# A batched category product with residual: an earlier first bias add, a new order of ScalarE's copies, and first loads from two queues

**Profiler page.** How to read it: one execution, slowest core, us unless ns; L and a number is a source line. 1 busy time by engine, 2 the same in 40 slices (tenths; PEclk the granted TensorE clock), 3 DMA queues, 4 the chain that set the end, 5 groups by cost and what they waited for, 6 DMA issues and landing times.

```text
span 55.8 us, 1798 instructions
## 1 busy us (share of the span) xinstructions
PE 44.6 (80%) x599; PEld 26.8 (48%) x599; DVE 30.1 (54%) x82; ACT 24.3 (44%) x37; POOL 2.1 (4%) x14
## 2 busy tenths in 40 slices
PE   0002992999859899989999999999999999999400
PEld 0001931542624566466664765665476657565000
DVE  1944947400866967095628906885864487046400
ACT  0090060000199105977680893089929914900000
POOL 5900000000000000000000000000000000000000
PEclk9999999999999999999999999999999999999999
DMA  0689999999999999999999999999999999999860
GB/s 0 187 267 206 323 316 345 401 402 402 386 389 386 388 383 398 369 379 391 385 400 372 386 385 388 391 377 383 386 386 392 405 408 394 404 407 354 308 225 10
DMA packets 10635, 19.34 MB, mean 347 GB/s; under 512 B 1090, under 2 KB 1410, under 8 KB 10626
## 3 DMA queue, kind: packets, MB, share of 16 engines
q1 hardware_dynamic: 10114, 18.37, 89.9%
q10 hardware_dynamic: 512, 0.85, 5.3%
HBM read 21.05 MB, written 4.19 MB: 453 GB/s over the span
## 4 chain that ended last, share of the span: by engine, by line
PE 69%; DMA 11%; DVE 5%; SPq 3%; issue 3%; DVEq 2%
PE out_ps L391 52%; PE xt_ps L359 12%; DMA w_sb<-in_L_cond_W 9%; SPq L182 2%; PE out_ps L370 2%; DMA ids_row<-in_itok_B 2%; PE out_ps L401 1%; DVEq L139 1%; SPq L139 1%; DVE w_sb L172 1%; DVE bias_parts L325 1%; DVE rest L320 1%; DVE head L317 1%; DVE x_sb L335 1%; DVE head L323 1%
## 5 line engine op out<-in xcount | busy, mean ns | idle before, releaser
L391 PE MATMUL out_ps<-w_sb,xt_sb 128*32 128x256 f32 x512 | 31.5, 397 | 1.5 <-DMA w_sb<-in_L_cond_W 1.1
L391 PEld LDWEIGHTS out_ps<-w_sb,xt_sb 128*32 128x32 f32 x512 | 16.6, 113 | 14.1 <-issue 4.9
L219 ACT ACTIVATE w_sb<-w_sb x28 | 15.7, 620 | 5.0 <-DMA w_sb<-in_L_cond_W 5.0
L331 DVE TENSOR_TENSOR x_sb<-out_ps,x_sb 128x512 f32<-128x512 f32 x15 | 10.4, 691 | 12.6 <-PE out_ps L391 12.0
L219 ACT ACTIVATE xt_sb<-xt_ps 128x1024 f32<-128x1024 f32 x8 | 8.2, 1020 | 16.7 <-PE xt_ps L359 16.7
L172 DVE COPY w_sb<-w_sb x28 | 10.8, 424 | 1.8 <-issue 1.5
L359 PE MATMUL xt_ps<-ident,x_sb 128*128 128x128 f32 x64 | 10.5, 312 | 0.0
L359 PEld LDWEIGHTS xt_ps<-ident,x_sb 128*128 128x128 f32 x64 | 8.8, 210 | 2.9 <-issue 2.8
L406 PE MATMUL out_ps<-same,counters 64*33 64x64 bf16 x1 | 0.2, 208 | 5.3 <-DVE same L285 5.3
L317 DVE CAST head<-out_ps 128x256 bf16<-128x256 f32 x2 | 0.8, 425 | 4.5 <-PE out_ps L401 4.5
L406 PEld LDWEIGHTS out_ps<-same,counters 64*33 64x33 bf16 x1 | 0.1, 102 | 5.2 <-issue 5.2
(11 more groups left out here) (40 smaller groups left out, 8.8 us busy)
## 6 DMA issues: line engine op xcount, KB each, us to landing
w_sb<-in_L_cond_W SPq DMA_DIRECT2D x64, 256.0 KB, 6.8
x_sb<-in_x SPq DMA_DIRECT2D x6, 512.0 KB, 8.3
out<-x_sb SPq DMA_DIRECT2D x6, 512.0 KB, 6.8
x_sb<-in_x ACTq DMA_DIRECT2D x3, 256.0 KB, 3.5
out<-x_sb SPq DMA_DIRECT2D x3, 256.0 KB, 3.7
x_sb<-in_x SPq DMA_DIRECT2D x1, 256.0 KB, 5.4
out<-x_sb SPq DMA_DIRECT2D x2, 128.0 KB, 2.5
table<-in_L_cond_b ACTq DMA_DIRECT2D x1, 64.0 KB, 3.2
```

Of the source, the lines that this page charges most:

```text
L219: return nc.scalar.activation(dst, src, ACT.Copy)
L331: nc.vector.tensor_tensor(x_sb[:, g], out_ps[g % OUT_BANKS][:], x_sb[:, g], ALU.add).then_inc(added, 1)
L391: made = nc.tensor.matmul(rows_ps(g, j)[b * M:(b + 1) * M], xt_sb[:, g // 2 % XT_RING, g % 2, j, e, b * M:(b + 1) * M], matrix(g * G + b)[ ...
```

**Timings so far.**

| | us |
|---|---|
| median of 3 runs (lowest, highest) | 57.34 (56.70, 57.76) |
| the profiled execution's own time | 57.58 |
| its span | 55.8 |

**Computes.**

```python
selected_W = W[cat_ids]          # 64 batches pick one of 64 matrices 256 x 256
selected_b = b[cat_ids]
out = jnp.einsum('bsd,bdh->bsh', x, selected_W) + selected_b[:, None, :]
return x + out                   # x is 64 x 64 x 256, all float32
```

**Change tried.** The four first matrices are issued by SyncE (0 and 2) and ScalarE (1 and 3) in turn, and ScalarE also issues the fourth x group, behind them; the third x group is issued ahead of the bias table. TensorE waits for one band's split instead of two before the first bias matmul, and gathers the second band behind the first four bias matmuls instead of ahead of the second pair's transposes. ScalarE copies two groups, not three, behind the eviction of the third pair's transposes, so that in the first half the groups 6, 8 and 10 are copied one eviction later than before.

```diff
+        def load_direct(eng, batches):
+            first = batches[0] // G * G
+            ids = values(eng, ids_row[0:1, first:first + G], C - 1)
+            for n in batches:
+                load_matrix(eng, n, ids[n - first] * (D * H))
...
             sp.wait_ge(ids_row_loaded, 16)
-            for g in range(OWN):
-                ids = values(sp, ids_row[0:1, g * G:(g + 1) * G], C - 1)
-                for b in range(G):
-                    load_matrix(g * G + b, ids[b] * (D * H))
-                if g == 0:
-                    load_x_head(sp, 3)
+            load_direct(sp, (0, 2))
+            load_direct(sp, (4, 5, 6, 7))
...
-            for g in range(2):
+            for g in range(3):
                 load_x_head(act, g)
             act.dma_start(table[:, :], bias).then_inc(table_loaded, 16)
-            load_x_head(act, 2)
+            act.wait_ge(ids_row_loaded, 16)
+            load_direct(act, (1, 3))
+            load_x_head(act, 3)
...
                 copy_transposes(m + 1)
-                until = 2 * m + (4 if m == 0 else 5)
+                until = 2 * m + (4 if 2 * m < LANDED else 5)
                 for g in range(placed, min(until, GROUPS)):
                     place_weights(act, copy, 0, g)
...
             products(0, False)
-            gather_bias(1)
             transpose_pair(1)
             pe.wait_ge(own_rows_made, 1)
-            pe.wait_ge(bias_split, BANDS)
+            pe.wait_ge(bias_split, 1)
             own_bias(0, False).then_inc(multiplied, 1)
             for g in range(1, TILES):
                 own_bias(g)
+            gather_bias(1)
             products(1)
             for m in range(1, PAIRS):
                 products(2 * m)
                 if m + 1 < PAIRS:
                     transpose_pair(m + 1)
+                if m == 1:
+                    pe.wait_ge(bias_split, BANDS)
```

More of the change, by code:

```diff
@@ L172, in place_weights, with load_matrix @@
                 copy(slot(slots[2 * i + 1]), slot(slots[2 * i])).then_inc(w_copied[mine], 1)
+        def load_matrix(eng, n, at, **how):
+            if n >= IN_FLIGHT:
+                eng.wait_ge(w_loaded[n - IN_FLIGHT], 16)
+            eng.dma_start(w_sb[:, n * MATRIX:(n + 1) * MATRIX], bass.AP(w.tensor, at, [[MATRIX, P], [1, MATRIX]]), **how).then_inc(w_loaded[n], 16)
+        def load_direct(eng, batches):
[3 more added lines that the diff above has]
+                load_matrix(eng, n, ids[n - first] * (D * H))
         @block.sync
@@ L194, in _ @@
                 for n in range(start, end):
-                    load_matrix(n, sources[n - start], bounds_check="skip_entire_dma")
+                    load_matrix(sp, n, sources[n - start], bounds_check="skip_entire_dma")
                     m, at = divmod(n, 2 * G)
```

**Effect.** The edit cost 5.6% of the run time.

| | before | changed |
|---|---|---|
| median, us (lowest to highest, 6 runs each) | 57.19 (56.70 to 58.82) | 60.23 (59.92 to 60.40) |
| the profiled execution, us | 57.58 | 59.92 |
| its span, us | 55.8 | 58.1 |

The changed kernel is slower: ratio 1.0561, 95% interval 1.0518 to 1.0605, or 3.04 us between the medians. The profiles differ by less, 2.34 us, because the profiled execution of before took 0.39 us more than its median and that of after 0.31 us less.

The account below looks back on a forecast made before the run. TensorE was taken to work without a gap from 18.5 us to the last products, with the end following it. Terms 1.0 + 1.3 - 0.3 - 0.2 = +1.8 us gave 59.1 us, range 57.9 to 60.1 us.

Parts of the forecast that it names:

- First loads: Fourth matrix's 5.16 us from issue to landing may shorten with two queues, counted as a gain of 0.3 us.
- ScalarE's order: Groups 6 and 10 wait 0.55 us each for ScalarE's copies, group 8 waits 0.2 us: 1.3 us lost together.
- The bias wait: Group 1 multiplies 0.9 us earlier, but the second gather and split move later, so group 2 comes 1.0 us later.
- The end: The end follows TensorE's last products, except that a last store with less ahead of it gives 0.2 us.

**Why the prediction was wrong.**

**The main cause of the slowdown is ScalarE's new order of copies.** From the start of group 4's products to the end of group 10's the kernel before took 16.55 us and the changed one 18.24 us. With the old order put back alone the stretch was 16.50 us and the kernel took 57.88 us, not 60.23 us (the stretch makes 1.74 us of this, and a start that ran faster in that execution the most of the rest), a ratio to before of 1.0112 (interval 0.9983 to 1.0241); with the new order alone in the kernel before the stretch was 18.24 us and its four executions took 58.15 to 59.73 us, where before took 56.98 us (median). The copies for groups 6, 8 and 10 used to be made ahead of the eviction of a pair's transposes; now they follow it, and from the end of the transposes to the group that waits 2.34 us pass, of which TensorE fills 1.80 us with one group's products.

The direction was foreseen, with 1.8 us; measured were 3.04 us, and the 60.23 us lie 0.13 us past the end of the range. Point by point:

- **First loads: this step failed.** The prediction counted a gain of 0.3 us from issuing the first four matrices on two queues. It was a loss: group 0's products began at 10.28 us instead of 9.64 us, and with the old issuing put back alone at 9.37 us, with a median 0.82 us below the changed kernel's; over all kernels tried they began at 10.21 to 10.45 us with the new issuing (four traces) and at 9.26 to 9.71 us with the old (four). The prediction named a reason against it, that the fourth matrix now stands behind three x groups and the table, but did not price it. The matrix was issued 0.21 us sooner than before (4.13 against 4.34 us), but took 6.01 us to land instead of 5.16 us. Below are the two queues' packets, megabytes and share up to the landing of the fourth matrix, first in the changed kernel (0 to 10.14 us; q10 is ScalarE's queue, q1 SyncE's), then in the kernel before (0 to 9.5 us):

```profile
q10 hardware_dynamic: 914, 1.59, 46.3%
q1 hardware_dynamic: 694, 1.15, 34.7%
```

```profile
q1 hardware_dynamic: 798, 1.34, 45.0%
q10 hardware_dynamic: 512, 0.85, 31.3%
```

  The DMA engines moved more per microsecond between 2 and 9.5 us (329 against 286 GB/s), but 2.74 MB instead of 2.19 MB had gone by when the fourth matrix was there: SyncE's queue carried group 1's matrices beside it. The Trainium skill, "DMA: Bandwidth & Descriptors", section "Issuing engines are not separate DMA queues", says that transfers of all issuing engines run on the same 16 DMA engines and interleave; the trace agrees so far as both queues took time of these 16 engines in the same stretch, 46.3% and 34.7%. Holding group 1's matrices back until the fourth had landed was not tried, so that this sharing makes the whole delay is read from the rows and not isolated.
- **ScalarE's order: right in kind, a term missing.** The prediction had groups 6, 8 and 10 start 0.55, 0.2 and 0.55 us late, 1.3 us together, counted from 1.80 us behind the group ahead. Counted so, they start 0.54, 0.22 and 0.54 us late (30.95 us behind transposes that end at 28.61 us; 36.38 behind 34.36 us; 41.82 behind 39.48 us), which is 1.3 us as forecast. What the sum lacked is the restart: products behind a wait take 1.93 us where the second half of an unbroken pair takes 1.80 us. Three times 0.13 us are 0.4 us, and 1.3 and 0.4 make the 1.7 us measured. A break costs 0.20 us in all beside the wait that the profile shows (3.59 us for an unbroken pair, 1.86 and 1.93 us for a parted one); 0.07 us of it stood in the prediction's starts. The Trainium skill, "TensorE: Matmul & The Clock Gate", section "Single matmul latency", puts the part of a single bf16 matmul's latency that does not depend on its columns at roughly 0.175 us; the 0.20 us of a break here are near it, though these products are float32 and no run here takes the parts apart.
- **The bias wait: the mechanism held, the price came out by luck.** That the time won at the shorter wait turns into a wait for VectorE is in the trace: TensorE waits 1.67 us for the copies for group 2, and with VectorE's second split moved behind these copies the wait was gone and the kernel took 58.43 us (there group 2 even starts 1.0 us sooner behind group 0 than before the change). Group 2 came 0.96 us later measured from group 0's start, 1.0 us by the prediction. But about half of that, 0.50 us, was transposes at the slow rate (1.66 against 1.16 us), and of the shift of group 0's residual add 0.4 us came back, as VectorE's sequencer had prepared the copies while the split still ran (from the add's start to the first copy 0.82 us, before 1.20 us). So the prediction had neither, and that its 1.0 us came out is luck. In time the part alone costs nothing that could be told apart: in the kernel before it gave a ratio of 1.0026 (interval 0.9992 to 1.0060), as what group 2 lost, 0.97 us, came back at the end of the span.
- **The end: 0.2 us foreseen, 0.98 us measured.** The prediction took the end to follow TensorE but for 0.2 us at the last store. From the end of the last products to the end of the span took 3.53 us before and 2.55 us after. Before, the DMA engines were still 0.91 busy with older stores during the last 3 us of products (343 GB/s), after only 0.30 (109 GB/s), and the last 128 KB stores took 2.5 and 1.9 us to land. That the stores' backlog makes the difference is read from these rows; no run took the stores away, and five other kernels of this case, with shares of 0.30 to 0.57, got back only 0.5 to 0.8 us.

In the traces the four terms are +0.64, +0.96, +1.69 and -0.98 us, 2.3 us, where the prediction had -0.3, +1.0, +1.3 and -0.2 us. The loads were 0.94 us worse than forecast and ScalarE's order 0.39 us, and the end gave back 0.78 us more, so the sum of the traces came within 0.5 us of the forecast by errors that partly cancel, which is luck too. The remaining 0.7 us to the medians' difference is that the profiled execution of before was slower than its median and that of after faster. Single parts moved the time by more or less than their stretch in the trace (2.35 us for ScalarE's 1.7 us), and how the 3.04 us divide over the parts stays open: the executions of one kernel differ by up to 2.4 us, and the traces in how long TensorE stays slow at the start.

**What to carry to other kernels.**

A wait that is shortened only pays if what it hides behind moves too: follow the work that was moved down the in-order queue of the next engine before counting the gain. Work that an engine does ahead of time, as ScalarE's copies here, is worth its lead exactly where the critical engine has less to do than the helper's chain takes; count every wait there with the cost of restarting the matmul stream (here 0.20 us). Before spreading first loads over two queues, add up the bytes that will have gone by when the last needed one lands, on both queues (here 2.74 instead of 2.19 MB).

**What was not expected of the hardware.**

- TensorE ran its first matmuls slowly for a length that differed between executions. A transpose took 417 ns at 5.4 us and 283 ns from 21.9 us on (medians, changed kernel), and group 0's 32 products 3.64 us where later groups took 1.93 us. The records do not show it as a clock: the granted clock reads 1.00, its level of 2.4 GHz, in both stretches. Ahead of group 0's products TensorE had been idle for 5.1 to 5.6 us, done 12 matmuls and idled again, 0.74 to 1.82 us in the eight traces. The slow stretch ended within group 0's products in one execution (3.32 us), ahead of the second gather in that of the kernel before (0.71 us), and only among group 1's products in two others (bias matmuls 0.62 us, later 0.33 us).
- A stretch that TensorE's order and ScalarE's copies set was the same in every trace to 0.05 us (18.24 or 18.25 us in five kernels with the new order, 16.50 to 16.55 us in three with the old), while total times of one kernel varied by up to 2.4 us: where the question is which stretch a change acts on, one trace decided more than several times.
